# Graph aggregation and expert FFN on one core: twelve tiles written out in place of eight

## The edit

One constant: the number of pairs of tiles that are written out ahead of the loop.

```diff
@@ -39,7 +39,7 @@
 SH2 = 128
 TOPK = 2
 LN_EPS = 1e-5
-PEEL = 4
+PEEL = 6
 RAW = 6
 R = 7
 RING = 5
```

## The program it belongs to

```python
def gnn(x, edge_src, edge_dst, edge_weight, eps, w1, b1, w2, b2):
    msgs = edge_weight[:, None] * x[edge_src]
    agg = jax.ops.segment_sum(msgs, edge_dst, num_segments=N)
    h = (1.0 + eps[0]) * x + agg
    return jax.nn.relu(h @ w1 + b1) @ w2 + b2

def ffn(x, ...):
    all_out = experts_mlp(x, eW1, eb1, eW2, eb2, eW3, eb3)   # 4 experts 256-128-64-256
    shared = shared_mlp(x, sW1, sb1, sW2, sb2, sW3, sb3)     # 256-256-128-256
    gates = softmax(x @ gW + gb)
    topv, topi = top_k(gates, 2)
    return shared + sum(take(all_out, topi) * softmax(topv))

x = x + gnn(layernorm(x), src, dst, edge_weight, ...)
x = x + ffn(layernorm(x), ...)
```

## Where the time went without the edit

| | before |
|---|---|
| median of 3 | 2156.28 us |
| profiled execution | 2159.76 us, span 2157.9 us |
| PE / PEld busy | 1877.0 / 1741.8 us |
| GpSimd (POOL) busy | 1580.6 us |
| VectorE (DVE) busy | 1293.5 us |
| ScalarE (ACT) busy | 531.8 us |
| chain that ended last | POOL 47%, PE 24%, issue 20%, DVE 4% |

### Profiler output for the unedited kernel

How to read it: one execution, slowest core, us unless ns; L and a number is a source line. 1 busy time by engine, 2 the same in 40 slices (tenths; PEclk the granted TensorE clock), 3 DMA queues, 4 the chain that set the end, 5 groups by cost and what they waited for, 6 DMA issues and landing times.

```text
span 2157.9 us, 47834 instructions
## 1 busy us (share of the span) xinstructions
PE 1877.0 (87%) x13411; PEld 1741.8 (81%) x13411; DVE 1293.5 (60%) x5943; ACT 531.8 (25%) x1812; POOL 1580.6 (73%) x1671
## 2 busy tenths in 40 slices
PE   2778899988988998989889888899898899889988
PEld 2767788888878887878878888888888888888887
DVE  7885666655565656555555555565555565555554
ACT  4443322222221222212121222122222122121223
POOL 7656777777777777777777777777777777777772
PEclk9988999998998999898998998898898899998999
DMA  9943344444444444444444444444444444444441
GB/s 376 334 152 115 110 126 127 126 119 126 121 124 119 126 123 123 126 119 127 119 126 119 126 119 126 119 127 125 121 125 120 119 126 126 119 127 119 126 119 53
DMA packets 129012, 287.42 MB, mean 133 GB/s; under 512 B 32048, under 2 KB 72112, under 8 KB 128976
## 3 DMA queue, kind: packets, MB, share of 16 engines
q0 software_dynamic: 79728, 217.82, 34.9%
q1 hardware_dynamic: 45936, 48.09, 6.8%
q10 hardware_dynamic: 3312, 21.10, 2.6%
HBM read 261.20 MB, written 25.69 MB: 133 GB/s over the span
## 4 chain that ended last, share of the span: by engine, by line
POOL 47%; PE 24%; issue 20%; DVE 4%; DMA 2%; ACT 1%; POOLq 1%; DVEq 0%; ACTq 0%; SPq 0%
POOL rows L282 47%; PE p_agg L605 11%; PE p_C L736 3%; PE p_A L882 2%; DVE bst L360 2%; PE p_B L730 2%; DMA rows<-xn,idx 2%; PE p_A L879 1%; PE p_A L877 1%; PE p_F L653 1%; PE p_D L855 1%; PE p_A L670 1%; DMA agg<-in_x 1%; PE p_F L713 1%; PE p_B L727 1%
## 5 line engine op out<-in xcount | busy, mean ns | idle before, releaser
L282 POOL DMA_INDIRECT rows<-xn,idx x1525 | 1448.7, 950 | 474.0 <-issue 450.7
L605 PEld LDWEIGHTS p_agg<-sel,rows 128*128 128x128 f32 x6644 | 870.2, 212 | 251.5 <-issue 171.3
L605 PE MATMUL p_agg<-sel,rows 128*128 128x64 f32 x6644 | 888.1, 296 | 193.5 <-DMA rows<-xn,idx 102.5
L588 DVE TENSOR_SCALAR sel<-iota_f,relc,wc 128x64 f32<-128x64 f32 x1502 | 365.8, 341 | 43.4 <-DVE grank L813 26.2
L756 ACT ACTIVATE s1T<-p_B,wpk 128x128 f32<-128x128 f32 x196 | 61.4, 364 | 659.8 <-PE p_B L730 659.7
L736 PE MATMUL p_C<-xn2T,wpk 128*128 128x128 f32 x1568 | 206.8, 289 | 0.0
L736 PEld LDWEIGHTS p_C<-xn2T,wpk 128*128 128x128 f32 x1568 | 199.8, 207 | 0.0
L763 ACT ACTIVATE e1T<-p_C,wpk 128x128 f32<-128x128 f32 x392 | 112.0, 368 | 128.0 <-PE p_C L736 128.0
L282 POOL DMA_INDIRECT rows<-in_x,src_i x102 | 97.4, 954 | 47.5 <-issue 29.0
L882 PE MATMUL p_A<-wpk,h2T 128*128 128x256 f32 x392 | 124.7, 450 | 0.0
L730 PE MATMUL p_B<-xn2T,wpk 128*128 128x128 f32 x784 | 123.4, 305 | 0.0
(11 more groups left out here) (112 smaller groups left out, 2200.3 us busy)
## 6 DMA issues: line engine op xcount, KB each, us to landing
rows<-xn,idx POOLq DMA_INDIRECT x1525
xn<-agg ACTq DMA_DIRECT2D x14, 896.0 KB, 5.2
xnt<-xn SPq DMA_DIRECT2D x98, 128.0 KB
xt<-in_x SPq DMA_DIRECT2D x98, 128.0 KB
out<-y SPq DMA_DIRECT2D x98, 128.0 KB
agg<-in_x ACTq DMA_DIRECT2D x9, 896.0 KB, 7.8
agg<-in_x SPq DMA_DIRECT2D x5, 896.0 KB, 12.5
wpk<-in_packed SPq DMA_DIRECT2D x7, 243.0 KB, 16.1
```

Of the source, the lines that this page charges most:

```text
L282: nc.gpsimd.indirect_dma_start(rows[:, st.par, k, :], None, table, bass.IndirectOffsetOnAxis(at, 0)).then_inc(rows_landed[b], 16)
L588: last = nc.vector.tensor_scalar(sel[:, g, n, :], iota_f[:], edge_node_of(st, g, k), edge_weight_of(st, g, k), ALU.is_equal, ALU.mult)
L605: last = nc.tensor.matmul(bank_[:, c * WIN:(c + 1) * WIN], rows[:, st.par, K0[g] + k, c * P:(c + 1) * P], sel[:, g, k, :], start=(k == 0), ...
```

## Measured

Run time went down by 0.53%.

The kernel after takes 2145.84 us (median of 6 runs, 2143.16 to 2148.85), the kernel before 2157.81 us in the runs beside it (2152.02 to 2160.78). The ratio is 0.9947, with a 95% interval of 0.9937 to 0.9958: 9 to 14 us faster.

What follows compares the result with a forecast made beforehand. GpSimd's gathers were taken to set the pace, limiting the gain to its stalls around tiles 6 to 9. Sum: 2156.3 - 5.5 + 0.5 = 2151.3 us; predicted 2151.5 us, 80% range 2146.5 to 2158.

Steps and rivals of the forecast that it cites:

- The mechanism: Tiles 6 and 7: ScalarE's six zeroing copies delay gate steps, VectorE and the tensor engine, so GpSimd's gathers stall.
- 5.5 us taken of the 8.7 us of stall: Tiles 6 to 9: 2.3 + 1.9 = 4.2 us of tensor engine waits, plus some VectorE delay, won back.
- Ceiling: Tiles 6 to 9: the change can win only GpSimd's three stalls after 190 us, less usual waits: 8.7 us.
- The copy of row numbers as a symptom: Before the gathers, VectorE's 0.16 us copy releases stalls of 3.51 and 4.91 us; late because VectorE and tensor engine are behind.
- The zeroing in tiles 10 and 11 does not reach the gathers: Rows buffered two tiles deep should absorb a delay of 2 to 3 us per tile; 0.5 us allowed.
- The tensor engine's gain on GpSimd: By tiles 10 and 11 the tensor engine should have gained up to 4 us per tile on GpSimd.
- Written-out code costs or brings little: Longer first load and longer code add little; the loop shows no extra gap against unrolled tiles.

## Looking back

### Why the prediction was wrong

The forecast was 2151.5 us with a range of 2146.5 to 2158, mostly within 0.3%; measured were 2145.84 us, a ratio of 0.9947 (0.9937 to 0.9958). The mechanism was right; the stall taken back was put too small, and some 2 to 3 us of the timed gain have no cause shown.

**The main cause.** GpSimd issues a gather every 1.25 us and sets the pace. In the kernel before, the six zeroing copies of 2.7 us on ScalarE came in tiles 6 and 7 (counted from 0), when the tensor engine had not yet caught up and had no slack towards the gathers. The copies held back the gate and layernorm steps, the tensor engine, and with it VectorE, and the gathers stalled by 9.1 us. Put in tiles 10 and 11, the copies stall nothing: the sum is 0.1 us, and on a repeat of both kernels 9.2 and 0.2 us. With eight tiles written out as before, and only the zeroing taken out of tiles 6 and 7 (three pieces moved to 10 us, three left out), 8.1 of the 9.1 us went, and the kernel took 0.9958 of the time before. With all the rest of the change but the zeroing put back in tiles 6 and 7, 7.4 us of stall stayed and the kernel took 0.9964 of the time before, against 0.9947 for the whole change. The stalls in the traces show the cause; the timed runs alone would not, as the intervals of these kernels overlap.

**The step that failed: 5.5 us taken of the 8.7 us of stall.** All of it went, 9.0 us by the distances (they count also a wait of 0.61 us that the three largest leave out). The 5.5 us were built on what the tensor engine was seen to wait for: 2.3 us before the transposes of xn2 (the second block's input) and 1.9 us for topw (the weights of the two chosen experts), with a little added for VectorE. That left out its speed. From 193 to 218 us the granted clock was 0.73 before and 1.00 without the zeroing there, and 187 matmul records passed where 129 had, with 1.2 us more of busy time: the work itself grew shorter, and no wait shows that. The tensor engine's timeline in the kernel before has one slot's 24 aggregation matmuls, waits of 1.04 us for topw and 2.44 us before the transposes, then the next slot's 24 and two groups of matmuls that read xn2 (start and length in us):

```profile
189.70 2.79 PE L605 MATMUL p_agg<-sel,rows 128*128 128x64 f32 x24
...
200.63 5.22 PE L605 MATMUL p_agg<-sel,rows 128*128 128x64 f32 x24
...
206.46 2.05 PE L730 MATMUL p_B<-xn2T,wpk 128*128 128x128 f32 x8
208.31 2.50 PE L736 MATMUL p_C<-xn2T,wpk 128*128 128x128 f32 x16
```

In the kernel after these take 1.14 and 1.95 us, and 24 aggregation matmuls 2.79 us:

```profile
198.83 1.14 PE L730 MATMUL p_B<-xn2T,wpk 128*128 128x128 f32 x8
199.81 1.95 PE L736 MATMUL p_C<-xn2T,wpk 128*128 128x128 f32 x16
...
207.03 2.79 PE L605 MATMUL p_agg<-sel,rows 128*128 128x64 f32 x24
```

The rows of busy time from 200 to 205 us, first before, then after (the clock is the third figure from the end):

```profile
200.00:205.00 5.00, 5.00 (x24) 4.82 (x23) 1.76 (x7) 0.00 (x0) 3.78 (x5) 0.50 0.36 99
```

```profile
200.00:205.00 5.00, 5.00 (x47) 5.00 (x47) 2.53 (x13) 1.95 (x7) 3.78 (x5) 1.00 0.56 163
```

The granted clock was 0.50 before, the lower level of 1.2 GHz, and 1.00 after. The three groups behind the waits took 9.77 us before and 5.88 us after: 3.9 us of slower work, about what the 5.5 us were short of 9.0. How much of it reached the gathers is not measured by itself. The prediction read 21.8 us busy from 193 to 218 us, against 17.1 us in a later tile, as a greater need; but the two stretches have 129 and 130 matmul records, at a clock of 0.73 and 0.95, and the clock was not read. With the zeroing put back it was 0.73 again, with it taken out of the kernel before 1.00.

**Ceiling: right in the traces, open in the timed runs.** The gain was said to be limited to GpSimd's stalls around tiles 6 to 9. The second pair of traces, whose paces are alike (1.2518 and 1.2513 us), differs by 9.9 us of span, 9.0 of them stall. The medians differ by 12.0 us; the interval reaches down to 9.1 us, so the 3 us above the stalls are not shown to belong to the change. But the middle came out above the stalls three times: 11.4 us by the ratio, 11.2 us on the repeat, 12.1 us with sixteen tiles, so they are not shown to be chance either. It took both to put 2145.84 below the range: 9.0 us alone, off the 2157.8 us that the kernel before took beside it, would give 2148.8 us, inside it.

**The copy of row numbers as a symptom: right.** The two large stalls were released by a VectorE copy of 0.16 us. With the copies put back and the zeroing left late, 0.7 us of stall was there; with the copies gone and the zeroing early, 7.4 us, now released by the matmuls. The name in the wait was that of a messenger. The code says why: at slot J VectorE copies the row numbers for slot J + 5 only once group J - 1 is used, which is the same group whose rows the gathers of slot J + 5 wait for, so the copy comes late whenever the matmuls do.

**The zeroing in tiles 10 and 11 does not reach the gathers: right, 0.5 us allowed, none seen.** The reason is slack. It can be read as the time from VectorE's add of a group, which follows the matmuls that free its rows, to the gather that reuses them. The timeline after has it for groups 28, 35 and 44, each time the add of the group six before and then the first gather:

```profile
217.20 0.29 DVE L624 TENSOR_TENSOR agg<-p_agg,agg 128x128 f32 x1 [0.39 <-issue]
224.13 0.94 POOL L282 DMA_INDIRECT rows<-xn,src_i  x1 [0.30 <-issue]
...
259.63 0.28 DVE L624 TENSOR_TENSOR agg<-p_agg,agg 128x128 f32 x1
274.31 0.94 POOL L282 DMA_INDIRECT rows<-xn,src_i  x1 [0.30 <-DVE idx L539]
...
331.56 0.29 DVE L624 TENSOR_TENSOR agg<-p_agg,agg 128x128 f32 x1
338.12 0.95 POOL L282 DMA_INDIRECT rows<-xn,idx  x1 [0.30 <-DVE idx L539]
```

(A wait of 0.30 us is the usual distance, whatever is named behind it.) The slack is 6.9 us, then 14.7 us at the start of the zeroing, then 6.6 us at its worst. The zeroing did not take all of these 8 us. By group 41 the slack is down to 9.1 us; it loses the rest to group 44 after the last copy, with a granted clock of 0.57 from 310 to 320 us and 0.74 from 320 to 330 us. With sixteen tiles written out and the zeroing in the same place these were 0.83 and 1.00, and the least slack was 10.0 us. Nor was the delay as small as forecast, 2 to 3 us per tile: from group 35 to 41, two tiles, the slack fell by 5.6 us, where it grew by 7.1 us (14.2 to 21.3 us) with eight tiles written out and no zeroing in tiles 6 and 7: over 6 us per tile between the two. The slack was enough for that too. In the kernel before it is 2.5 us at group 28. The tensor engine's gain on GpSimd was put at up to 4 us per tile; in the kernel after it is 14.3 us in 3.7 tiles, from 0.4 us at group 24 to 14.7 us at group 35, 3.9 us per tile.

**Written-out code costs or brings little: not refuted, and not settled.** Sixteen tiles took 0.9944, twelve 0.9947. But twelve tiles with the zeroing still in tiles 6 and 7 took 0.9964 (0.9951 to 0.9976), a gain of 5 us or more by its interval, and its trace shows 1.7 us less stall and a span only 0.6 us below that of the kernel before at the same pace. These two spans are from two chips, so which of the two is the truer measure is open.

### What to carry to other kernels

Bulk work on an engine that is off the critical path belongs where the engines that it holds up have slack towards the pacemaker; measure that slack as the time from the release of a buffer to its next use, and compare it with the length of the bulk work. When a stall is released by a tiny instruction, look at what made that instruction late, and when a delay near TensorE is removed, compare its granted clock and the number of matmuls per stretch too, since a sum of its waits leaves out work that gets shorter. Before a difference spread thinly over a long loop is put down to a change, look for it in a part whose code did not change.

### What was not expected of the hardware

The pace of the gathers varies by execution: eight traces have mean distances from 1.2507 to 1.2549 us over gathers 300 to 1600, either near 1.251 us (four traces) or near 1.254 us (four), both for the same unchanged kernel before. The difference is there from the start: over gathers 9 to 50, whose code is the same in all, the first trace of before has 1.2535 us (one distance over 1.3 us left out), its second and the first of after 1.2512 us. Over the whole kernel it makes some 5 us, about half of this change's gain. It is not the chip alone: of the four experiment kernels, all traced on one chip, one had 1.2514 us and three 1.2537 to 1.2540 us. What sets it was not found.

A gather's record of 0.95 us is not the whole of the gather. By the Trainium skill (Perfetto Trace Analysis, "DMA Instruction — SWDGE (GPSIMD)") the profile ends it when the last of GpSimd's cores that make the descriptors is done, not when the data has moved. The trace of the kernel before agrees: 54 times between 600 and 2080 us aggregation matmuls wait for their rows, and they start 2.0 us (median, never under 1.8 us) after the record of their group's last gather has ended.

The tail after the last gather was 40.6 to 41.2 us in seven traces and 45.4 us in the first one of after. There the granted clock fell to 0.65 and again to 0.76 inside the tail; the second trace of the same kernel had 1.00 in all of it. Rows of the first, then of the second, from 7 us after the last gather:

```profile
2108.73:2115.73 7.00, 6.38 (x36) 6.17 (x36) 1.67 (x6) 1.73 (x7) 0.00 (x0) 0.65 0.00 0
...
2122.73:2129.73 7.00, 6.89 (x35) 5.40 (x35) 2.55 (x12) 0.94 (x5) 0.00 (x0) 0.76 0.07 22
```

```profile
2110.39:2117.39 7.00, 6.38 (x54) 5.63 (x54) 3.43 (x17) 3.64 (x13) 0.00 (x0) 1.00 0.00 0
...
2124.39:2131.39 7.00, 6.66 (x59) 6.09 (x58) 4.72 (x27) 3.81 (x15) 0.00 (x0) 1.00 0.04 14
```

In about the same busy time 36 and 35 matmul records stand against 54 and 59. A single trace of a kernel can so be 5 us off at its end alone.
